# A two-layer graph network: one-pass projection in the head, 64 one-hot entries instead of 56, fewer semaphore counts on TensorE

## The chip, the cores and the metric

One core of a Trainium2 chip runs the whole program. The metric is the device time of one execution in microseconds (us); the time of a kernel is the median over its runs. Engines are named as in the profile: PE (matmul; PEld its weight loads), DVE (vector), ACT (scalar), POOL (gather and scatter descriptors), SP (most other DMAs; SPq is its queue).

## The reference

Two graph layers over 3125 nodes with 64 features and 100000 edges, sorted by destination, each followed by a layer norm of x plus the layer's output.

```python
# layer 0: h1..h4 = x @ W[type of node] + b[type of node]
w5e = edge_feat @ W5[edge_type] + b5[edge_type]
num = sum(h3[dst] * (h4[src] + w5e), axis=-1)
score = softmax((num / 4)[:, None], axis=-1)[:, 0]     # over one element
msg = score[:, None] * (h2[src] + w5e)
out = h1 + segment_sum(msg, dst)
# layer 1, with f = the normed result
m = relu(f[src] + edge_feats @ We + be) + 1e-7
a = segment_softmax(m, dst)
out = (f + segment_sum(m * a, dst)) @ Wm + bm
```

## The kernel before

Nodes lie in 25 tiles (NT) of 125 (NP). Edges are padded to 98 chunks (CHUNKS); a chunk holds 512 edges of the first half of the list and 512 of the second, one on partitions 0 to 63, the other on 64 to 127. Since edges are sorted by destination, sums over a destination are scans along the edges, and the last edge of each node is read afterwards by a gather.

The program is written out by hand, one instruction stream for each engine, ordered by semaphores; nothing schedules it. Its stages are: the head (0 to 164 us), the loop over chunks of layer 0, "stage 0" (to 976), a layer norm, the loop of layer 1 (from 1017), and a tail.

**Head.** POOL gathers 25 found rows of `dst` (L597) from which DVE finds each node's first and last edge (L1145). PE makes the projections: x stands in `x_typed`, one copy for each node type with the other type's columns zero, and each tile takes two matmuls. First h2 and h4 of all tiles (L851, 128 columns, four banks of PSUM), then h1 and h3 (L858). ACT copies them to `H` (L686, L689). SP writes columns h2 and h4 to the table `d_h24` in DRAM (L444). Then POOL gathers the source rows of the first eight chunks (L619; the ring has eight places), and scatters h3 of the 25 tiles to `d_inj` (L641), which had to be zeroed by 28 DMAs (L427, L455, L460). SP corrects one row (L499), loads `inj` for two chunks (L479), then `x_sb` (L503), `bm`, and from chunk 2 on the inputs of each chunk. A slot load (`load_pick`, L495) stands among these, at a chunk that its unit's first piece decides.

**One-hot entries.** POOL doesn't fetch all source rows. Of a chunk in `PICKED` (56 of 98) one of four row tiles in each half is made by PE: DVE compares slot numbers of the edges with node numbers (`one_hot0`, L1203), and PE multiplies the table of nodes, split in three bf16 parts (`table0`), by the resulting one-hot matrices (L897). Two picked chunks are a unit; a unit takes 25 node tiles, so 25 one-hots on DVE and 75 matmuls of 512 columns on PE; ACT copies the result. POOL then issues six gathers for such a chunk instead of eight. Pieces of this work (`PIECES`) are dealt out: the first PICK_LEAD units in two pieces each ahead of the loop, the others about 6.9 tiles an iteration. DVE builds one piece more than the ones ahead before its loop begins.

**Stage 0.** An iteration on PE is a piece, `project0` of the next chunk (L906, L879/L884), `turn_inj` (L919), `numerator` (L934), `difference` (again L879/L884), `turn_prob` (L943) and `turn_run` (L952) of earlier chunks. DVE masks the edge features (L1221), scans h3 along the edges (L1230), multiplies (L1238), reduces the score (L1209), takes the maximum and the sum over the softmax's one element (L1212, L1243), and scans the messages (L1260). POOL's gathers of chunk c wait for `q2_ready` of chunk c-8, which PE raises in `difference`.

**Layer 1** has the same frame: 588 gathers (L629), one-hots (L995), and the transposes `turn1`.

Of the kernel before, what the change touches and what calls it, by code (L numbers as in the profile page):

```python
# [25 lines left out]
C = 64  # L26
# [26 lines left out]
FIRST = 6 * NP  # L53
# [15 lines left out]
PICK_LEAD = 3  # L69
PICK_RING = 6  # L70
PICKED = sorted([*range(0, CHUNKS, 2), 13, 25, 37, 49, 61, 73, 85])
# [4 lines left out]
while PIECES[-1][1] < UNITS * NT:  # L76
    PIECES.append((PIECES[-1][1], min(UNITS * NT, PICK_LEAD * NT + round(6.9 * (len(PIECES) - AHEAD_PIECES + 1)))))


def gnn_program(nc, t, out):  # L80
# [3 lines left out]
    with ctx:  # L84
# [121 lines left out]
        top, total, inv = ([sb(f"{n}{s}", [P, TILES, 2]) for s in range(2)] for n in ("top", "total", "inv"))  # L206
# [63 lines left out]
        bank = [pb(f"bank{b}", CH) for b in range(4)]  # L270
        q_sum = [wide[0][:, s * CH:(s + 1) * CH] for s in range(2)]
# [20 lines left out]
        masked, q4_ready, q2_ready, injT = sems("masked"), sems("q4_ready"), sems("q2_ready"), sems("injT")  # L292
        keep_copied, q2_copied, h3_ready, prod_ready = sems("keep_copied"), sems("q2_copied"), sems("h3_ready"), sems("prod_ready")
        num_ready, score_ready, diff_ready = sems("num_ready"), sems("score_ready"), sems("diff_ready")
# [3 lines left out]
        run_ready, runT, staged, stored = sems("run_ready"), sems("runT"), sems("staged"), sems("stored")  # L298
# [93 lines left out]
        row_piece = {7: 0}  # L392
        scatter_piece = {0: 1, 9: 2, 18: 3}
# [6 lines left out]
        def _(sp):  # L400
# [39 lines left out]
            of_node = d_h24.rearrange("(i p) c -> p i c", i=NT)  # L440
            for i, k in ((0, 10), (10, 19), (19, NT)):
                sp.wait_ge(s_sel, k)
                for a, b in ((0, WHOLE), (WHOLE, NP)):
                    sp.dma_start(of_node[a:b, i:k, :], H[a:b, i:k, C:3 * C]).then_inc(s_h24, 16)  # L444
# [11 lines left out]
            sp.wait_ge(s_slots, 48)  # L456
            for u in range(SLOTS):
                sp.dma_start(slots_of_unit(u), rows_of_unit(u)).then_inc(slots_in[u], 16)
# [31 lines left out]
            sp.wait_ge(s_injzero, 16 * ZEROS)  # L490
            sp.dma_start(idx[:, RING:CHUNKS, :], all_idx[:, RING:CHUNKS, :]).then_inc(s_idx[1], 16)

            def load_pick(u):
                sp.wait_ge(hot_ready[0], last_piece(u - SLOTS) + 1)
                sp.dma_start(slots_of_unit(u), rows_of_unit(u)).then_inc(slots_in[u % SLOTS], 16)  # L495

# [82 lines left out]
        def _(pool):  # L579
# [4 lines left out]
            pool.iota(pick_i[:, :], pattern=[[NP, NT]], base=0, channel_multiplier=1).then_inc(s_iota, 1)  # L584
# [83 lines left out]
            for i in range(NT):  # L668
                pool.indirect_dma_start(out=H_all[:, i, 0:2 * C], out_offset=None, in_=d_run1,  # L669
# [4 lines left out]
        def _(act):  # L674
# [9 lines left out]
            for i in range(NT):  # L684
                act.wait_ge(s_proj, i + 1)
                act.activation(H[:, i, C:3 * C], bank[i % 4][0:NP, 0:2 * C], ACT.Copy).then_inc(s_sel, 1)  # L686
            for i in range(NT):
                act.wait_ge(s_proj, NT + i + 1)
                act.activation(H[:, i, :].rearrange("p (q c) -> p q c", q=4)[:, 0::3, :],  # L689
                               bank[(NT + i) % 4][0:NP, 0:2 * C].rearrange("p (q c) -> p q c", q=2), ACT.Copy).then_inc(s_sel, 1)  # L690
            act.wait_ge(s_sel, 2 * NT)
# [804 lines left out]
```

## Time and profile before

| | us |
|---|---|
| median of 3 runs | 1823.45 (1823.18 to 1826.03) |
| profiled execution | 1825.17 |
| its span | 1823.3 |
| busy PE / DVE / POOL / ACT | 1598.6 / 1626.9 / 1320.7 / 792.6 |
| mean granted TensorE clock | 0.947 |

The span runs from the first to the last instruction of the profiled execution, and 1.87 us lie outside it. Busy times are sums over the whole span, so they don't tell which engine sets the pace in which stage. In a timeline row the bracket gives the idle time of the engine just before, and what ended it; a row without one follows the row above without a gap. The starts of matmuls are recorded, their ends are modelled: distances between starts tell more than durations.

### The profile page before, as it was taken

Reading aid. Unit: us, or ns where it says so; the run is one execution under the profiler, and the core shown is the slowest. Engines: PE = TensorE matmul, PEld = TensorE weight load, DVE = VectorE, ACT = ScalarE, POOL = GpSimd, SP = SyncE. Lnnn points to the kernel's source line nnn. Section 1 sums busy time; section 2 is a strip of 40 time slices with the busy share of each in tenths; the row PEclk is TensorE's granted clock in tenths of the full one; section 3 lists DMA queues with packets and bytes.
Section 4 is the critical chain, followed back from the end, with each engine's and each line's share of the span. In section 5 each row is a group of like instructions: output and inputs, shape, how many; then the busy total and the mean of one; then the engine's idle time right before and its main releaser. Section 6 shows DMA issues by size and latency. Waiting matters only on the chain.

```text
span 1823.3 us, 28562 instructions
## 1 busy us (share of the span) xinstructions
PE 1598.6 (88%) x8670; PEld 1004.5 (55%) x8670; DVE 1626.9 (89%) x3312; ACT 792.6 (43%) x1508; POOL 1320.7 (72%) x1377
## 2 busy tenths in 40 slices
PE   6595999999999999999952599999999999999953
PEld 6543666666666666666641255555555555555533
DVE  7542999999999999999977599999999999999986
ACT  4200333333333333333331266666666666666651
POOL 7674777777777777777774677777777777777745
PEclk9897999999999999999985799999999999999965
DMA  9983666566666666666662265566666666666641
GB/s 308 347 240 86 179 170 182 173 179 174 177 185 169 183 170 183 170 185 170 177 179 67 47 175 184 183 185 186 187 187 187 188 185 184 183 184 184 183 149 54
DMA packets 216894, 322.23 MB, mean 177 GB/s; under 512 B 62283, under 2 KB 124292, under 8 KB 216613
## 3 DMA queue, kind: packets, MB, share of 16 engines
q1 hardware_dynamic: 128822, 147.60, 27.9%
q0 software_dynamic: 44016, 70.01, 17.1%
q10 hardware_dynamic: 43904, 102.79, 15.0%
q8 instruction: 71, 1.16, 0.3%
q14 instruction: 81, 0.66, 0.1%
HBM read 186.98 MB, written 133.22 MB: 176 GB/s over the span
## 4 chain that ended last, share of the span: by engine, by line
POOL 42%; PE 39%; issue 14%; DMA 2%; DVE 2%; ACT 1%; SPq 0%; ACTq 0%; POOLq 0%; DVEq 0%
POOL rows L629 31%; PE wide L897 20%; POOL block L619 6%; PE wide L906 4%; PE wide L879 4%; PE bank L952 2%; PE bank L934 2%; PE bank L919 2%; PE bank L943 2%; POOL rows L619 1%; POOL typed L651 1%; POOL d_inj L641 1%; PE bank L851 1%; PE wide L884 1%; POOL H L669 1%
## 5 line engine op out<-in xcount | busy, mean ns | idle before, releaser
L629 POOL DMA_INDIRECT rows<-d_x,idx x588 | 557.3, 948 | 186.3 <-issue 178.9
L619 POOL DMA_INDIRECT block<-d_h,idx x496 | 482.3, 972 | 151.2 <-issue 150.9
L995 PE MATMUL wide<-late,ntype_i 125*128 125x512 bf16 x975 | 220.2, 381 | 49.7 <-DVE ntype_i L1343 49.7
L897 PE MATMUL wide<-late,typed 125*128 125x512 bf16 x728 | 220.1, 384 | 18.8 <-DVE late L1203 18.8
L619 POOL DMA_INDIRECT rows<-d_h,idx x176 | 168.2, 956 | 78.5 <-issue 52.7
L995 PE MATMUL wide<-edge_lists,ntype_i 125*128 125x512 bf16 x936 | 209.9, 379 | 0.0
L897 PE MATMUL wide<-edge_lists,typed 125*128 125x512 bf16 x672 | 199.9, 379 | 0.0
L995 PEld LDWEIGHTS wide<-late,ntype_i 125*128 125x128 bf16 x975 | 96.0, 99 | 155.7 <-DVE ntype_i L1343 50.1
L1230 DVE TENSOR_TENSOR_SCAN h3d<-keep,h3d,bank 128x512 f32<-128x512 bf16 x98 | 125.1, 1277 | 50.8 <-PE bank L919 38.4
L718 ACT ACTIVATE q_sb<-wide 128x512 f32<-128x512 f32 x98 | 58.4, 596 | 244.3 <-PE wide L884 159.2
L995 PEld LDWEIGHTS wide<-edge_lists,ntype_i 125*128 125x128 bf16 x936 | 91.9, 98 | 100.2
L799 ACT ACTIVATE bank<-prob_wide 128x512 f32<-128x512 f32 x98 | 58.9, 602 | 196.2 <-DVE block L1383 194.1
L897 PE MATMUL wide<-late,ntype_i 125*128 125x512 bf16 x364 | 139.6, 384 | 0.0
L712 ACT ACTIVATE keep_late<-keep 128x512 bf16<-128x512 bf16 x98 | 61.7, 629 | 165.5 <-DVE run L1260 165.5
L1203 DVE TENSOR_SCALAR late<-msg,pick_of 125x512 bf16<-125x512 f16 x364 | 115.8, 382 | 17.7 <-PE wide L897 17.6
L1358 DVE TENSOR_TENSOR_SCAN h3d<-bank,h3d,keep 128x511 f32<-128x511 f32 x98 | 125.5, 1281 | 3.5
L1260 DVE TENSOR_TENSOR_SCAN run<-keep_late,run,bank 128x512 f32<-128x512 bf16 x98 | 125.4, 1280 | 3.5
L897 PE MATMUL wide<-edge_lists,ntype_i 125*128 125x512 bf16 x336 | 127.3, 379 | 0.0
L1378 DVE TENSOR_TENSOR_SCAN block<-bank,block 128x512 f32<-128x512 f32 x98 | 124.3, 1269 | 2.6 <-ACT bank L799 2.6
L897 PEld LDWEIGHTS wide<-late,typed 125*128 125x128 bf16 x728 | 72.4, 100 | 96.7 <-issue 23.0
L1383 DVE TENSOR_TENSOR_SCAN block<-bank,block,run 128x512 f32<-128x512 f32 x98 | 122.8, 1253 | 0.0
L1006 PE MATMUL wide<-ident,block 128*128 128x128 f32 x784 | 114.7, 290 | 8.9 <-ACT block L812 7.9
(226 smaller groups left out, 3336.6 us busy)
## 6 DMA issues: line engine op xcount, KB each, us to landing
d_run<-block ACTq DMA_DIRECT2D x98, 512.0 KB
d_inj<-zeros SPq DMA_DIRECT2D x28, 896.0 KB, 15.2
inj<-d_inj SPq DMA_DIRECT2D x98, 256.0 KB
d_run<-stage ACTq DMA_DIRECT2D x98, 256.0 KB
feat<-in_ea16x3T SPq DMA_DIRECT2D x196, 96.0 KB
types<-d_type SPq DMA_DIRECT2D x196, 64.0 KB
keep<-d_keep SPq DMA_DIRECT2D x196, 64.0 KB
keep<-d_pen SPq DMA_DIRECT2D x196, 64.0 KB
```

Of the source, the lines that this page charges most:

```text
L619: pool.indirect_dma_start(out=ring[c % RING][:, j, h, :], out_offset=None, in_=d_h24, in_offset=bass.IndirectOffsetOnAxis(ap=idx[:, c, at: ...
L629: pool.indirect_dma_start(out=rows1[c % RING1][:, j, h, :], out_offset=None, in_=d_x1, in_offset=bass.IndirectOffsetOnAxis(ap=idx[:, c, at ...
L879: ins = pe.matmul(q_sum[s][:, j:CH:TILES], rows[j][:, which:4 * C:2], ident[:, :], is_transpose=True, start=False, stop=True, skip_group_c ...
L897: ins = pe.matmul(p_pick[s][:, 0:cols], table0[n][:, k, :], hot0[b][:, k - b * KT, 0:cols], start=(k == 0 and n == 0), stop=(k == NT - 1 a ...
L995: ins = pe.matmul(p_hot[s], table[q][:, SPLIT * k:SPLIT * (k + 1), :].rearrange("p b c -> p (b c)"), hot[s][:, k, :], start=(k == 0 and q ...
L1006: ins = pe.matmul(p_out1[:, q * CH + j * P:q * CH + (j + 1) * P], src[:, j:CH:TILES], ident[:, :], is_transpose=True, start=True, stop=True)
L1203: ins = dve.tensor_scalar(hot0[b][:, k - b * KT, 0:cols], pick_slots[u % SLOTS][0:NP, 0:cols], pick_of[:, k:k + 1], None, ALU.is_equal)
L1230: dve.tensor_tensor_scan(h3d[s][:, :], keep[s][:, :], p_inj[:, :], h3d[1 - s][:, CH - 1:CH], ALU.mult, ALU.add).then_inc(h3_ready[s], 1)
L1260: dve.tensor_tensor_scan(run[s][:, :], keep_late[s][:, :], p_prob[:, :], run[1 - s][:, CH - 1:CH], ALU.mult, ALU.add).then_inc(run_ready[s ...
L1358: dve.tensor_tensor_scan(before[s][:, 1:CH], p_m[c % 3][:, 0:CH - 1], keep[s][:, 1:CH], before[s][:, 0:1], ALU.max, ALU.add).then_inc(befo ...
L1378: dve.tensor_tensor_scan(run_s[s][:, :], p_decay[:, :], expm[s][:, :], run_s[1 - s][:, CH - 1:CH], ALU.mult, ALU.add).then_inc(s_run[s], 1)
L1383: dve.tensor_tensor_scan(run_n[s][:, :], p_decay[:, :], mexp[s][:, :], run_n[1 - s][:, CH - 1:CH], ALU.mult, ALU.add).then_inc(n_run[s], 1)
```

## The change

The change has five parts.

1. `PICKED` grows to 64 chunks, so 32 units. Five units instead of three are made ahead of the loop (ten pieces), and the loop takes 7.3 tiles a piece.
2. The head is rebuilt. One pass of 25 tiles makes all four projections, 256 columns a matmul, two tiles in a bank, over all eight banks of PSUM (`p_proj`); ACT makes 13 copies and itself issues the writes of `d_h24`. `x_typed` is laid out so that tile i holds the nodes p * 25 + i. SP's order changes with it: slot loads first, then weights and zeros. POOL's found-row gathers wait for the projection at the 13th and 20th.
3. DVE's two subtractions that split the table in parts (L1190, L1192) move forward, the first into the loop over found rows.
4. Maximum and sum over the softmax's one element are dropped; the score and its exponential stand in their place.
5. Semaphores of PE (`q4_ready`, `num_ready`, `runT`) are dropped. Who waited for them waits for a later count of PE; in layer 1 the two transposes of a chunk raise one count. `turn_run` stands before `turn_prob`.

```diff
-PICK_LEAD = 3
+PICK_LEAD = 5
-PICKED = sorted([*range(0, CHUNKS, 2), 13, 25, 37, 49, 61, 73, 85])
+PICKED = sorted([*range(0, CHUNKS, 2), *range(11, CHUNKS - 2, 6)])
...
-        top, total, inv = ([sb(f"{n}{s}", [P, TILES, 2]) for s in range(2)] for n in ("top", "total", "inv"))
+        top, total = ([b[:, :, :, :] for b in of] for of in (score, expo))
...
+        p_proj = [b[0:NP, n * CH:(n + 1) * CH] for b, cols in ((wide[0], 2 * CH), (wide[1], 2 * CH), *((b, CH) for b in bank))
+                  for n in range(cols // CH)]
...
+            for u in range(SLOTS, PICK_LEAD):
+                load_pick(u)
             sp.wait_ge(s_injzero, 16 * ZEROS)
...
-                for u in range(SLOTS, UNITS):
+                for u in range(max(SLOTS, PICK_LEAD), UNITS):
                     if c == max(2, first_piece(u) - AHEAD_PIECES - 3):
                         load_pick(u)
...
+                if i in (12, 19):
+                    pool.wait_ge(s_proj, 4 if i == 12 else 7)
...
+            for n in range(KT):
+                i, k = 2 * n, min(2 * n + 2, NT)
+                act.wait_ge(s_proj, n + 1)
+                act.activation(H[:, i:k, :].rearrange("p i c -> p (i c)"), p_proj[n % len(p_proj)][:, 0:(k - i) * 4 * C], ACT.Copy).then_inc(s_sel, 1)
+                for first, behind in ((0, 10), (10, 20), (20, NT)):
+                    if k == behind:
+                        act.wait_ge(s_sel, n + 1)
+                        for a, b in ((0, WHOLE), (WHOLE, NP)):
+                            act.dma_start(of_node[a:b, first:behind, :], H[a:b, first:behind, C:3 * C]).then_inc(s_h24, 16)
...
             pe.wait_ge(s_w31, 64)
             for i in range(NT):
...
+                for k in range(2):
+                    ins = pe.matmul(p_proj[of % len(p_proj)][:, at:at + 4 * C], x_typed[k][:, i * NP:(i + 1) * NP], w_nodes[:, k, :],
+                                    start=(k == 0), stop=(k == 1))
+                if i % 2 or i == NT - 1:
+                    ins.then_inc(s_proj, 1)
...
-                for work, d in ((project0, 1), (turn_inj, 1), (numerator, 0), (difference, 0), (turn_prob, -1), (turn_run, -2)):
+                for work, d in ((project0, 1), (turn_inj, 1), (numerator, 0), (difference, 0), (turn_run, -2), (turn_prob, -1)):
...
-                dve.wait_ge(num_ready[s], r + 1)
+                dve.wait_ge(q2_ready[s], r + 1)
...
-                dve.tensor_reduce(top[s][:, :, :], score[s][:, :, :, :], AX.X, ALU.max).then_inc(softmax_step[s], 1)
...
-                dve.tensor_reduce(total[s][:, :, :], expo[s][:, :, :, :], AX.X, ALU.add).then_inc(softmax_step[s], 1)
```

DVE where its loop begins: before, with unit 3's slots (`slots_in_3`) as the last that it waits for ahead of the first mask (`featm`):

```order
L1203 TENSOR_SCALAR edge_lists<-msg,pick_of 125x512 [waits picked_1]
L1203 TENSOR_SCALAR edge_lists<-msg,pick_of 125x512 x11
L1203 TENSOR_SCALAR late<-msg,pick_of 125x512 [waits picked_0,slots_in_3]
L1203 TENSOR_SCALAR late<-msg,pick_of 125x512 x6
L1221 SCALAR_TENSOR_TENSOR featm<-types,type_of_row,feat 128x512 [waits feat_in_0]
```

and after, where the places of slots 0 and 1 are used a second time, by units 4 and 5:

```order
L1214 TENSOR_SCALAR late<-msg,pick_of 125x512 [waits picked_0,slots_in_0]
L1214 TENSOR_SCALAR late<-msg,pick_of 125x512 x12
L1214 TENSOR_SCALAR edge_lists<-msg,pick_of 125x512 [waits picked_1]
L1214 TENSOR_SCALAR edge_lists<-msg,pick_of 125x512 x11
L1214 TENSOR_SCALAR late<-msg,pick_of 125x512 [waits picked_0,slots_in_1]
L1214 TENSOR_SCALAR late<-msg,pick_of 125x512 x6
L1230 SCALAR_TENSOR_TENSOR featm<-types,type_of_row,feat 128x512 [waits feat_in_0]
```

The first mask now stands behind a one-hot of unit 5. SP, where that unit's slots are loaded (`msg<-d_pick`); before, the load behind `x_sb` is unit 4's:

```order
L491 DMA idx<-in_src 128x90x8 [waits s_injzero]
L499 DMA d_inj<-fix 1x64 [waits s_inj,s_fix_row]
L479 DMA inj<-d_inj 128x512 [waits s_fixed]
L503 DMA x_sb<-in_x 125x1600
L504 DMA sign<-in_bm 125x64
L495 DMA msg<-d_pick 128x2x256 [waits hot_ready_0]
```

and after, unit 4's ahead of the wait for the zeros, unit 5's and 6's behind `x_sb`:

```order
L492 DMA msg<-d_pick 128x2x256 [waits hot_ready_0]
L497 DMA idx<-in_src 128x90x8 [waits s_injzero]
L501 DMA d_inj<-fix 1x64 [waits s_inj,s_fix_row]
L479 DMA inj<-d_inj 128x512 [waits s_fixed]
L505 DMA x_sb<-in_x 125x1600
L506 DMA sign<-in_bm 125x64
L492 DMA msg<-d_pick 128x512 [waits hot_ready_0]
L492 DMA msg<-d_pick 128x2x256 [waits hot_ready_0]
```

Unit 4's load moved forward past the waits for zeros, scatters and the corrected row; unit 5's stands behind them all. ACT in the head, after (before, 50 copies stand here and the writes of `d_h` are SP's):

```order
L693 ACTIVATE H<-bank 125x512 [waits s_proj] x3
L693 ACTIVATE H<-wide 125x512 [waits s_proj] x2
L698 DMA d_h<-H 112x10x128 [waits s_sel]
L698 DMA d_h<-H 13x10x128
L693 ACTIVATE H<-wide 125x512 [waits s_proj] x2
L693 ACTIVATE H<-bank 125x256 [waits s_proj]
L698 DMA d_h<-H 112x5x128 [waits s_sel]
L698 DMA d_h<-H 13x5x128
L700 ACTIVATE typed<-H 125x3200 [waits s_sel]
```

The writes of the last five tiles stand behind the last copy.

## Rows read from the trace of the kernel before

**Rows 1.** Windows: busy us of PE, PEld, DVE, ACT, POOL; granted clock, DMA share, GB/s.

```profile
17.50:39.50 22.00, 22.00 (x102) 21.73 (x102) 19.74 (x58) 6.65 (x24) 17.34 (x14) 1.00 1.02 381
...
400.00:800.00 400.00, 400.00 (x2331) 262.69 (x2330) 384.78 (x873) 142.89 (x296) 303.68 (x317) 1.00 0.63 176
...
1100.00:1700.00 600.00, 557.56 (x2926) 319.96 (x2924) 594.39 (x1042) 372.11 (x643) 453.61 (x481) 1.00 0.61 185
```

**Rows 2.** Chain that ended last, by engine (part 4 of the page).

```profile
POOL 42%; PE 39%; issue 14%; DMA 2%; DVE 2%; ACT 1%; SPq 0%; ACTq 0%; POOLq 0%; DVEq 0%
```

**Rows 3.** Timeline of PE, one iteration: start, us, line, operands, count.

```profile
408.94 1.02 PE L906 MATMUL wide<-featm,w 128*128 128x512 f32 x2
...
410.14 0.39 PE L884 MATMUL wide<-typed,ident 128*128 128x128 f32 x2
...
410.37 0.60 PE L919 MATMUL bank<-ident,inj 128*128 128x128 f32 x4
...
410.81 0.64 PE L934 MATMUL bank<-ident,prod 128*128 128x128 f32 x4
...
412.68 0.60 PE L897 MATMUL wide<-edge_lists,typed 125*128 125x512 bf16 x2
...
417.22 1.02 PE L906 MATMUL wide<-featm,w 128*128 128x512 f32 x2
```

**Rows 4.** Timeline of PE behind the last piece; in brackets the idle time before.

```profile
900.92 1.02 PE L906 MATMUL wide<-featm,w 128*128 128x512 f32 x2
...
905.76 1.13 PE L906 MATMUL wide<-featm,w 128*128 128x512 f32 x2 [0.93 <-DVE featm L1221]
...
911.79 1.13 PE L906 MATMUL wide<-featm,w 128*128 128x512 f32 x2 [0.72 <-DVE featm L1221]
...
923.47 1.13 PE L879 MATMUL wide<-ident,block 128*128 128x128 f32 x4 [4.53 <-DMA block<-d_h,idx]
...
940.59 1.13 PE L879 MATMUL wide<-ident,block 128*128 128x128 f32 x4 [5.18 <-DMA block<-d_h,idx]
```

**Rows 5.** Timeline of POOL: first early gather, last scatter, restart, last gather, next stage.

```profile
52.63 0.94 POOL L619 DMA_INDIRECT rows<-d_h,idx  x1 [9.52 <-DMA d_h<-H]
...
158.59 0.97 POOL L641 DMA_INDIRECT d_inj<-H,first_i  x1 [0.30 <-issue]
...
175.53 0.98 POOL L619 DMA_INDIRECT rows<-d_h,idx  x1 [15.97 <-PE wide L884]
...
954.28 0.94 POOL L619 DMA_INDIRECT rows<-d_h,idx  x1 [0.30 <-issue]
...
976.15 0.94 POOL L651 DMA_INDIRECT typed<-d_run,last_i  x1 [20.92 <-DMA d_run<-stage]
```

**Rows 6.** Timeline of PE: first one-hot matmuls, and the restart behind inj.

```profile
88.36 1.01 PE L897 MATMUL wide<-late,typed 125*128 125x512 bf16 x2 [18.75 <-DVE late L1203]
...
164.46 1.11 PE L919 MATMUL bank<-ident,inj 128*128 128x128 f32 x4 [18.63 <-DMA inj<-d_inj]
```

**Rows 7.** Groups of PE by line and shape, 0 to 66 us: busy us, mean ns.

```profile
L851 PE MATMUL bank<-w_nodes,typed 65*125 65x128 f32 x100 | 22.0, 421 | 17.5 <-DVE typed L1092 17.5
```

**Rows 8.** Timeline of SP and ACT: the writes of d_h24, the last copy.

```profile
41.17 8.80 SPq L444 DMA_DIRECT2D d_h<-H  x6
...
62.84 0.28 ACT L689 ACTIVATE H<-bank 125x128 f32<-125x128 f32 x1 [0.66 <-PE bank L858]
```

**Rows 9.** Line L495 (slot loads): duration ns min/median/max, first and last start.

```profile
L495 SPq DMA_DIRECT2D msg<-d_pick x24: 394/586/591, 163.5 to 838.3; - x24
...
DMA to landing us min/median/max: 3.7/3.9/11.6
```

**Rows 10.** Timeline of DVE in one iteration.

```profile
405.98 0.16 DVE L1212 TENSOR_REDUCE top<-score 128x8 f32<-128x8 f32 x1
...
408.18 0.14 DVE L1243 TENSOR_REDUCE total<-expo 128x8 f32<-128x8 f32 x1
...
408.68 2.17 DVE L1203 TENSOR_SCALAR edge_lists<-msg,pick_of 125x512 bf16<-125x512 f16 x7
```

More of the change, by code:

```diff
@@ L205, in gnn_program @@
         score, diff, expo, prob = ([sb(f"{n}{s}", [P, TILES, 2, 1]) for s in range(2)] for n in ("score", "diff", "expo", "prob"))
-        top, total, inv = ([sb(f"{n}{s}", [P, TILES, 2]) for s in range(2)] for n in ("top", "total", "inv"))
+        top, total = ([b[:, :, :, :] for b in of] for of in (score, expo))
+        inv = [sb(f"inv{s}", [P, TILES, 2, 1]) for s in range(2)]
         stage0 = [sb(f"stage0_{s}", [P, TILES, 2 * C]) for s in range(2)]
@@ L389, in wait @@
                 eng.wait_ge(semaphore, count)
-        row_piece = {7: 0}
-        scatter_piece = {0: 1, 9: 2, 18: 3}
+        of_node = d_h24.rearrange("(p i) c -> p i c", i=NT)
+        row_piece = {5: 0, 6: 1, 7: 2}
+        scatter_piece = {0: 3, 6: 4, 12: 5, 18: 6}
         def selected_ahead(eng, p):
@@ L438, in _ @@
             sp.dma_start(d_run1[EP:EP + 1, C:2 * C], zeros[0:1, 0:C]).then_inc(s_lists, 16)
[L440 to L444, printed above, removed]
+            sp.wait_ge(s_slots, 48)
+            for u in range(SLOTS):
+                sp.dma_start(slots_of_unit(u), rows_of_unit(u)).then_inc(slots_in[u], 16)
             sp.wait_ge(s_wzero, 2)
@@ L682, in _ @@
                                accum_out=full_rows[:, i:i + 1]).then_inc(s_signs, 1)
[L684 to L691, printed above, removed]
+            for n in range(KT):
[7 more added lines that the diff above has]
+                            act.dma_start(of_node[a:b, first:behind, :], H[a:b, first:behind, C:3 * C]).then_inc(s_h24, 16)
+            act.wait_ge(s_sel, KT)
             act.activation(by_table(table0[0]), H_by_table, ACT.Copy).then_inc(s_rounded, 1)
@@ L933, in numerator @@
                 for j in range(TILES):
-                    ins = pe.matmul(p_num[:, j * P:(j + 1) * P], prod[s][:, j:CH:TILES], ident[:, :], is_transpose=True,
-                                    start=True, stop=True)
-                ins.then_inc(num_ready[s], 1)
+                    pe.matmul(p_num[:, j * P:(j + 1) * P], prod[s][:, j:CH:TILES], ident[:, :], is_transpose=True,
+                              start=True, stop=True)
             def turn_prob(s, r, c):
@@ L1235, in products @@
                 dve.wait_ge(h3_ready[s], r + 1)
-                dve.wait_ge(q4_ready[s], r + 1)
-                wait(dve, num_ready[s], r)
+                if c == CHUNKS - 1:
+                    dve.wait_ge(last_rows, 1)
+                wait(dve, q2_ready[s], r)
                 dve.scalar_tensor_tensor(prod[s][:, :], h3d[s][:, :], 0.25, q_sum[s], ALU.mult, ALU.mult).then_inc(prod_ready[s], 1)
@@ L1258, in message_sums @@
                     dve.wait_ge(run_ready[1 - s], r + s)
-                wait(dve, runT[s], r)
                 dve.tensor_tensor_scan(run[s][:, :], keep_late[s][:, :], p_prob[:, :], run[1 - s][:, CH - 1:CH],
@@ L1374, in sums @@
                 dve.wait_ge(decay_ready[s], r + 1)
-                dve.wait_ge(runT[s], EACH + 2 * r)
+                wait(dve, turned[s], r)
                 if not first:
```

92 lines of the change are left out of this document (45 added, 47 removed).

## The prediction

> **What bounds the kernel now.** I read the windows first, to see which engine is full in which stage. Between 400 and 800 us, inside the loop of the first layer ("stage 0"), PE is busy 400.00 of 400.00 us, DVE 384.78 and POOL 303.68; between 1100 and 1700, in the second layer, PE is busy 557.56 of 600 and DVE 594.39 [rows 1]. The chain of waits names POOL with 42% and PE with 39% [rows 2], so a share of the span doesn't settle the bound; stage 0 has to be opened.
>
> Second, PE's timeline of two iterations of that loop. One starts its projection (L906) at 408.94, the next at 417.22: 8.28 us. From 408.94 to 412.68 run the seven small steps, 3.74 us; then come the one-hot matmuls L897 until 417.22, 4.54 us for 7 node tiles of three matmuls, 0.6486 us a tile [rows 3]. No row names an idle time. So PE sets the pace. As a check: 90 iterations and 618 tiles lie between 164.46, where PE leaves its wait for inj, and 900.92, where the last piece of one-hots ends; 90 x 3.74 + 618 x 0.6486 = 737.4 against 736.5 [rows 4, 6]. Behind the last piece it is DVE that paces (905.76 to 911.79, 6.03 us an iteration), and twice a late gather (waits of 4.53 and 5.18 us) [rows 4].
>
> Third, POOL. From 175.53 to 955.22 it issues 616 gathers, 1.266 us each, which is 8.66 us a chunk and so slower than PE; it starts eight chunks ahead, and the two waits at the end show that this lead is then used up [rows 4, 5]. Stage 0 ends at 976.15 [rows 5].
>
> Fourth, the head: POOL's 56 early gathers can start at 52.63, after the table d_h24 is written; with the 25 scatters behind them they run until 159.56, and PE waits for inj until 164.46 [rows 5, 6]. So the start of the gathers sets the start of the loop.
>
> **The change part by part.** All sums are made in the profiled execution (1825.17 us, its span 1823.3).
>
> *Projection.* Before, 100 records of 128 columns (L851) take 22.00 us, 0.22 each, and then 100 more (L858) follow; only the first set is needed for d_h24 [rows 7]. Now one set of 100 records of 256 columns makes all four tables. The spacing of 0.22 is twice that of the same 128-column type at L884 (410.14 to 410.37 for two, 0.115) [rows 3, 7]. Although the window from 17.5 to 39.5 lists clock 1.00 [rows 1], this is what 1.2 GHz instead of 2.4 GHz gives. I expect the same clock, since the engine does the same work from the same start. At 0.44 a record the set takes 44.0 us and ends near 61.5. From below, at the spacing of L884, it is 23 us.
>
> That LDWEIGHTS are now half as many could shorten it too, but in that window PE is busy 22.00 of 22 us and PEld 21.73 beside it [rows 1]: the loads are covered. The Trainium skill, "TensorE: Matmul & The Clock Gate", Part 3 (The mechanism), says weight loads overlap with running matmuls only where the row group differs; here all use the same rows, so by that rule 100 loads fewer would be some 20 us less of head. The trace contradicts it.
>
> *Writing d_h24.* The last copy of ACT follows PE by 0.66 us and takes 0.28 [rows 8]; it has 256 columns now, so 1.0 us with the lag: 62.5. Two DMAs on ACT's own queue follow, at 1.47 us each (8.80 for six [rows 8]), 65.4, and 2.66 us from the end of the last issue (49.97) to POOL's first gather: 68.1 instead of 52.63. Bounds: issues of 0.4 us as SP's later ones [rows 9] give 66; a landing as slow as 11.6 us, the slowest shown for slot loads [rows 9], gives 75. I take 68, since the same writes stood in the same zero-fill traffic before. The two waits of POOL for the projection in the found-row gathers end before that, and so do the writes of the first 20 tiles.
>
> *From there to the loop.* The 56 gathers and 25 scatters are as before: 106.93 us to 175.0. inj lands 4.90 later: 179.9 [rows 5, 6].
>
> *A wait that moves.* DVE's program now builds eleven pieces before the first mask instead of seven, and the eleventh belongs to unit 5. Its slots are loaded by SP at c == 2, behind the wait for the scatters, the two loads of inj, and x_sb. Such a load stands there in before too (for a unit needed later); it is issued at 163.5 and lands 11.6 us later, the slowest of 24 with a median of 3.9 [rows 9]. Queued behind DVE's waiting instruction are mask, expand and products of chunk 0; for them wait PE's eleventh piece, project0 and everything after, and through q2_ready POOL's chunk 8. So the loop starts at 179.9 - 0.96 + 11.6 + 2.2 (seven one-hots, 2.17 [rows 10]) = 192.7. PE has its ten pieces ready by then: 125 x 0.6486 = 81.1 after 88.36 [rows 6]. Undelayed, the term is a slot load of 3.9: 185.0; if it costs nothing, 179.9.
>
> *64 entries.* Sixteen gathers fewer, 100 node tiles more: 50 ahead (covered by the wait for the scatters), 50 in the loop. The loop has 93 pieces with 675 tiles: 675 x 0.6486 = 437.8, plus 92 x 3.74 + 1.8 for the first = 345.9, together 783.7; the last piece's iteration ends at 976.4. DVE has 7.26 one-hots and two small reductions less per iteration and stays below PE's 8.45. POOL needs 600 x 1.266 = 760 us from about 206 (192.7, two pieces of 4.7 and small steps) and ends at 966, so it no longer holds PE at the end.
>
> *The rest of stage 0.* Before, from the end of the last piece's iteration (900.92 + 3.74) to 976.15: 71.5 us. Now the two gather waits (9.71) go, two of the 6.03 us iterations lie inside the loop (12.06), and the softmax loses two reductions of 0.16 and 0.14 us [rows 10] in some seven iterations (2.1): 47.6. Inside the loop these reductions are hidden by PE. Stage 0 ends at 1024.0 instead of 976.15: +47.8.
>
> *Semaphore counts.* The four transposes L919, the last with an increment, take 0.44 us (410.37 to 410.81), 0.11 each, as the pair before them without one: no price to see, so nothing [rows 3]. Above: DVE and ACT now wait for a later matmul in two places; both have slack inside PE's 8.28 us. Bounds -8 to +4 over 98 chunks. The same skill page, Part 3 (The cost: per-tile semaphore tail), fits 26.3 ns to each increment; with three gone in 98 chunks that would be an estimate of 8 us less.
>
> *Second layer.* Nothing that DVE or POOL issues there changes, DVE is busy 99% [rows 1], and one increment in place of two on PE lies beside it: 0.
>
> Sum: 1825.17 + 47.8 = 1873.0; the median of the runs is 1.72 below the profiled one: 1871.
>
> **Rivals.**
> *POOL paces the loop, and PE's full row is only modelled ends.* For it: the chain's 42% [rows 2], gathers without a gap, and the two waits at the end [rows 4]. Then sixteen gathers save 16 x 1.266 = 20.3, the later start costs 15.5, and the slot wait hides behind POOL's own lead: 1819, faster. It decides only where PE's iteration is under POOL's 8.44 us a chunk (760/90), with room for the slot wait; against it stands 0.6486 a tile without any gap, 8.45 an iteration. 5%.
> *The head runs at 2.4 GHz, or loads were its limit.* Then the projection ends near 40.5, gathers start at 47, and the loop at 171.6: +26.7, 1850. For it: the listed 1.00 [rows 1]. Against: 0.22 spacing over 22 us without a change. 15%.
> *The slot load isn't late*, as its packets overtake x_sb: 7.7 to 12.8 us less, 1859 to 1864. 18%.
> *d_h24 lands late in the zero traffic*: gathers at 75, 1878. 10%.
> *Increments or waits cost something*: 1863 to 1875. 8%.
> *The loop's extra tiles and head cancel against the freed waits, no change*: it needs the 2.4 GHz head, an early slot load and cheap increments at once (26.7 - 10 - 8 = +9), and some more. 4%.
>
> **How the numbers follow.** The likeliest, 40%: 1871, its own range 1862 to 1880. The range 1840 to 1882 takes in the head at full clock with the increments' gain, and the late landing. About 0.2%, 3.6 us, is what a measurement of this kernel can tell from no change. Faster: the first rival and a little for what no row shows, 7%; within: 4%; slower: 89%.
>
> **What would show it.** Projection: records of 256 columns 0.44 apart until about 61; POOL's first gather near 68. Slots: PE idle from about 176 to 192, released by DVE's one-hots, and the load landing 11 us after its issue. Loop: 7-tile iterations still 8.28 us with PE without a gap, 93 of them, and no wait for gathers behind them. Stage 0 ends near 1024, and the rest takes the same 847 us. I am wrong if the iteration itself is shorter, if POOL starts at about 47, or if the second layer gets shorter.

## The result

The changed kernel takes 1884.64 us (median of 9 runs, 1880.00 to 1899.97), the kernel before 1825.11 (10 runs, 1822.88 to 1826.03): a ratio of 1.0349 with an interval of 1.0321 to 1.0377. It is slower, by 59.5 us where 48 were forecast, and 2.6 us outside the stated range. The profiled execution took 1896.16 us (span 1894.3), so it is one of the longer runs; the places below are read in it. The forecast's sum for a profiled execution was 1873.0, and 1896.16 is 23.2 above that; the median is 13.6 above the forecast's 1871.

| | before | forecast | after |
|---|---|---|---|
| projection ends | 62.8 | 61.5 | 60.6 |
| POOL's first early gather | 52.63 | 68.1 | 92.68 |
| PE starts the loop | 164.46 | 192.7 | 211.49 |
| end of the last piece's iteration | 904.7 | 976.4 | 998.8 |
| stage 0 ends | 976.15 | 1024.0 | 1046.62 |
| from there to the span's end | 847.2 | 847.2 | 847.7 |

The chain of waits by engine (it answers to [rows 2]) has PE ahead of POOL now:

```profile
PE 45%; POOL 35%; issue 12%; DMA 4%; DVE 2%; ACT 1%; SPq 0%; ACTq 0%; DVEq 0%; POOLq 0%
```

and in the window from 400 to 800 us, PE is full as in [rows 1], while DVE's 384.78 us have become 365.19:

```profile
400.00:800.00 400.00, 400.00 (x2317) 259.75 (x2315) 365.19 (x767) 139.58 (x291) 301.68 (x315) 1.00 0.62 172
```

POOL's timeline after, the rows that answer to [rows 5] (start, duration, line, operands; in brackets the idle time before):

```profile
92.68 0.94 POOL L623 DMA_INDIRECT rows<-d_h,idx  x1 [43.02 <-DMA d_h<-H]
...
193.19 0.97 POOL L645 DMA_INDIRECT d_inj<-H,first_i  x1 [0.30 <-issue]
...
229.09 0.98 POOL L623 DMA_INDIRECT rows<-d_h,idx  x1 [34.93 <-PE wide L891]
...
992.46 0.94 POOL L623 DMA_INDIRECT rows<-d_h,idx  x1 [0.30 <-issue]
...
1046.62 0.94 POOL L655 DMA_INDIRECT typed<-d_run,last_i  x1 [53.21 <-DMA d_run<-stage]
```

The first gather waited 43.02 us for d_h24, where it had waited 9.52. From the first gather to the end of the last scatter it is 101.5 us (194.16 - 92.68) against 106.93, since DVE's two subtractions were over before these late gathers began (what they do to a gather is shown with the softmax below). POOL's last gather ends at 993.4, 53 us ahead of the end of stage 0; before it was 20.9. So POOL doesn't end the stage any more.

PE's timeline after: the projection, the restart ([rows 6]), and the loop's last iterations ([rows 4]):

```profile
31.38 13.86 PE L864 MATMUL bank<-w_nodes,typed 65*125 65x256 f32 x32
...
45.03 13.86 PE L864 MATMUL wide<-w_nodes,typed 65*125 65x256 f32 x32
...
58.68 1.91 PE L864 MATMUL bank<-w_nodes,typed 65*125 65x256 f32 x4
...
211.49 1.03 PE L904 MATMUL wide<-late,typed 125*128 125x512 bf16 x2 [39.63 <-DVE late L1214]
...
989.33 1.02 PE L913 MATMUL wide<-featm,w 128*128 128x512 f32 x2
...
993.07 0.60 PE L904 MATMUL wide<-edge_lists,typed 125*128 125x512 bf16 x2
...
999.86 1.12 PE L913 MATMUL wide<-featm,w 128*128 128x512 f32 x2 [0.93 <-DVE featm L1230]
```

From 31.38 to 45.03 it is 32 records of 256 columns, 0.427 us each, twice the spacing of the 128-column type. The seven small steps still take 3.74 us (989.33 to 993.07). Behind the last piece no wait for a gather is left: the 0.93 us is DVE's mask.

Why d_h24 came late is read in ACT's queue, in SP's and in the DMA queues. ACT issues the last two writes at 61.04, for 1.94 us; SP begins its later zero fills at 51.37, where before they came at 54.59, behind the last write of the table (49.97) [rows 8]. The rows are the changed kernel's ACT and SP, then SP of the kernel before:

```profile
61.04 1.94 ACTq L698 DMA_DIRECT2D d_h<-H  x2
...
51.37 3.31 SPq L458 DMA_DIRECT2D d_inj<-zeros  x4
...
54.59 3.56 SPq L455 DMA_DIRECT2D d_inj<-zeros  x4
```

This is the traffic from 62 to 86 us (queue, packets, MB, share of 16 engines; q10 is ACT's, q1 SP's with the zero fill):

```profile
q1 hardware_dynamic: 1390, 8.82, 92.4%
...
q10 hardware_dynamic: 1390, 0.70, 9.9%
```

1390 packets on the one queue, 1390 on the other. A packet of ACT's is a 512-byte row of the table (0.70 MB / 1390 = 504 bytes on the mean), one of the other queue 6.3 kB on the mean, so while both queues had work the table got 7% of the bytes that moved. The last 15 tiles are 15 x 125 = 1875 rows; at 1390 in 24 us they would take 32 us, an estimate. In the kernel before the whole table was written ahead of the later zero fill, on the same queue, 11 us from its first issue to POOL's first gather.

### The profile page after: what moved, and what is told of

It is laid out like the page before. It is cut to its first block, busy times and chain, and to the rows that moved or that the text cites. A ratio compares the mean times of both kernels' runs of the same rounds, so it can differ in the third digit from the quotient of the medians.

```text
span 1894.3 us, 28783 instructions
## 1 busy us (share of the span) xinstructions
PE 1657.5 (87%) x8886; PEld 1019.5 (54%) x8886; DVE 1633.2 (86%) x3216; ACT 792.1 (42%) x1487; POOL 1305.5 (69%) x1361
## 4 chain that ended last, share of the span: by engine, by line
PE 45%; POOL 35%; issue 12%; DMA 4%; DVE 2%; ACT 1%; SPq 0%; ACTq 0%; DVEq 0%; POOLq 0%
POOL rows L633 29%; PE wide L904 23%; PE wide L913 4%; PE wide L886 4%; PE bank L959 2%; PE bank L942 2%; PE bank L950 2%; PE bank L928 2%; POOL block L623 2%; DMA d_h<-H 2%; PE wide L864 1%; PE wide L891 1%; POOL typed L655 1%; POOL d_inj L645 1%; POOL H L675 1%
## 5 line engine op out<-in xcount | busy, mean ns | idle before, releaser
L623 POOL DMA_INDIRECT block<-d_h,idx x482 | 463.3, 961 | 150.7 <-issue 144.8
L904 PE MATMUL wide<-late,typed 125*128 125x512 bf16 x832 | 251.0, 384 | 48.0 <-DVE late L1214 48.0
L1003 PE MATMUL wide<-late,ntype_i 125*128 125x512 bf16 x975 | 220.4, 381 | 49.7 <-DVE ntype_i L1350 49.7
L904 PE MATMUL wide<-edge_lists,typed 125*128 125x512 bf16 x768 | 228.5, 379 | 0.0
L1003 PE MATMUL wide<-edge_lists,ntype_i 125*128 125x512 bf16 x936 | 209.9, 379 | 0.0
L1214 DVE TENSOR_SCALAR late<-msg,pick_of 125x512 bf16<-125x512 f16 x416 | 131.4, 382 | 72.7 <-DMA msg<-d_pick 50.1
L904 PE MATMUL wide<-late,ntype_i 125*128 125x512 bf16 x416 | 159.2, 383 | 0.0
L904 PEld LDWEIGHTS wide<-late,typed 125*128 125x128 bf16 x832 | 81.9, 99 | 138.2 <-DVE late L1214 40.1
L904 PE MATMUL wide<-edge_lists,ntype_i 125*128 125x512 bf16 x384 | 145.5, 379 | 0.0
L1214 DVE TENSOR_SCALAR edge_lists<-msg,pick_of 125x512 bf16<-125x512 f16 x384 | 122.0, 382 | 14.4 <-PE wide L904 14.4
```

Of the source, the lines that this page charges most:

```text
L623: pool.indirect_dma_start(out=ring[c % RING][:, j, h, :], out_offset=None, in_=d_h24, in_offset=bass.IndirectOffsetOnAxis(ap=idx[:, c, at: ...
L904: ins = pe.matmul(p_pick[s][:, 0:cols], table0[n][:, k, :], hot0[b][:, k - b * KT, 0:cols], start=(k == 0 and n == 0), stop=(k == NT - 1 a ...
L1003: ins = pe.matmul(p_hot[s], table[q][:, SPLIT * k:SPLIT * (k + 1), :].rearrange("p b c -> p (b c)"), hot[s][:, k, :], start=(k == 0 and q ...
L1214: ins = dve.tensor_scalar(hot0[b][:, k - b * KT, 0:cols], pick_slots[u % SLOTS][0:NP, 0:cols], pick_of[:, k:k + 1], None, ALU.is_equal)
```

## The experiments

Two groups: kernels made from the changed one (a_...), and from the kernel before (b_..., c_..., d_...). In every kernel the profiled stretch is read at the same places as above. Kernels before, run beside them, had medians of 1824.05 to 1825.41.

### The zero fill held back

```diff
+            sp.wait_ge(s_h24, 16 * 6)
             for z in range(ZEROS_EARLY, ZEROS_NEXT):
                 sp.dma_start(flat[z], zeros[:, :]).then_inc(s_injzero, 16)
```

> The changed kernel, with SP waiting for d_h24 before it issues the 21 later zero fills. Theory 1 (the table's 512-byte packets take turns with the zero fill's 7168-byte packets on every DMA engine): with the fills held back the last piece lands about 3 us after its issue, POOL's first gather comes at 64 to 68 us instead of 92.7, and the time falls by 25 us against the changed kernel's profiled execution (1896.2), to about 1871. Theory 2 (ACT's own queue, or the new node order of the table, makes the write slow): first gather still near 90, time unchanged.

Measured: 1871.76 us (4 runs, 1870.29 to 1875.61), ratio 1.0267 (1.025 to 1.0285). POOL in its timeline:

```profile
64.84 0.94 POOL L624 DMA_INDIRECT rows<-d_h,idx  x1 [15.00 <-DMA d_h<-H]
...
203.71 0.98 POOL L624 DMA_INDIRECT rows<-d_h,idx  x1 [32.31 <-PE wide L892]
...
1021.28 0.94 POOL L656 DMA_INDIRECT typed<-d_run,last_i  x1 [53.25 <-DMA d_run<-stage]
```

The first gather comes 27.8 us earlier than in the changed kernel, with ACT's queue and the new node order left as they are. Stage 0 ends 25.3 us earlier, and the profiled execution is 25.1 us shorter; the median falls by half as much, 12.9. Theory 2 falls: the zero fill made the table late. That the two queues took turns is read from the equal counts of packets, which are equal in shorter stretches too (583 and 583 from 66 to 76 us, 571 and 571 from 76 to 86). The runs also lie within 5.3 us, not 20, which fits a landing that depends on how far the fills had got; what made the changed kernel's runs differ by 20 us stays open, and with it how late the table lands in a run of the median's length.

### Unit 5's slots early

```diff
-            for u in range(SLOTS, PICK_LEAD):
+            for u in range(SLOTS, PICK_LEAD + 1):
                 load_pick(u)
...
-                for u in range(max(SLOTS, PICK_LEAD), UNITS):
+                for u in range(max(SLOTS, PICK_LEAD + 1), UNITS):
```

In the changed kernel DVE waited for this load (issue on SP, then DVE's timeline):

```profile
198.09 0.83 SPq L492 DMA_DIRECT2D msg<-d_pick  x2
...
209.51 1.93 DVE L1214 TENSOR_SCALAR late<-msg,pick_of 125x512 bf16<-125x512 f16 x7 [50.08 <-DMA msg<-d_pick]
```

> As the run before, and unit 5's slots are loaded early, beside unit 4's, not behind x_sb. Theory (the loop's start waits for this load, 11.4 us in the changed kernel, and for seven one-hots): PE restarts when inj lands and the time falls by another 11 to 14 us, to about 1858. Rival (another load of the same queue is late then, or POOL holds the loop's start): no more than 4 us.

Measured: 1854.62 us (4 runs, 1852.41 to 1855.89), 17.1 below the run before, somewhat more than expected. POOL's restart shows it whole:

```profile
186.33 0.98 POOL L624 DMA_INDIRECT rows<-d_h,idx  x1 [14.92 <-PE wide L892]
```

It moves from 203.71 to 186.33, 17.4 us: the late landing, the seven one-hots behind it, and PE's slow first piece go together. In the changed kernel that piece takes 6.77 us (211.49 to 218.26) instead of 4.54: the granted clock is 0.50 (1.2 GHz) while PE stands idle from 175 to 211 us, 0.66 on the mean from 211 to 218.4, and 1.00 (2.4 GHz) behind that. The term is right, and 3 us more than the 11 to 14 expected.

### The new head with the old 56 entries

```diff
-PICK_LEAD = 5
+PICK_LEAD = 3
-PICKED = sorted([*range(0, CHUNKS, 2), *range(11, CHUNKS - 2, 6)])
+PICKED = sorted([*range(0, CHUNKS, 2), 13, 25, 37, 49, 61, 73, 85])
...
-    PIECES.append((PIECES[-1][1], min(UNITS * NT, PICK_LEAD * NT + round(7.3 * ...
+    PIECES.append((PIECES[-1][1], min(UNITS * NT, PICK_LEAD * NT + round(6.9 * ...
```

The zero fill is held back as in the first run.

> The changed kernel with the 56 entries, the three units ahead and the 6.9 tiles of before, and the fills held back as in the first run: the new head, softmax and semaphore counts alone. Theory (PE sets the pace of stage 0): from the landing of inj to the end of stage 0 it takes 805 to 812 us, as before (811.7), instead of some 850; about 1830 to 1836. Rival (POOL sets the pace): 16 gathers more cost 20 us against the second run, about 1878.

Measured: 1841.45 us (4 runs, 1840.67 to 1842.23). PE's restart behind inj, a wait for a gather near the end, and the end of stage 0 on POOL:

```profile
176.50 1.11 PE L929 MATMUL bank<-ident,inj 128*128 128x128 f32 x4 [31.04 <-DMA inj<-d_inj]
...
956.69 1.13 PE L887 MATMUL wide<-ident,block 128*128 128x128 f32 x4 [5.61 <-DMA block<-d_h,idx]
...
992.05 0.94 POOL L656 DMA_INDIRECT typed<-d_run,last_i  x1 [19.32 <-DMA d_run<-stage]
```

From inj to the end of stage 0 it is 815.6 us, 4 more than before (811.7) and outside the 805 to 812 expected; the time missed its range by 5 us. The waits for gathers are back. Dropping the softmax reductions costs as much in a kernel that POOL ends (below), and is part of this one. Against the run with 64 entries and early slots it is 13.2 us faster. The 64 entries cost time even where their slot load costs none. What is left, 16.9 us over the kernel before, is mostly the head: inj lets PE restart 12.0 us later than before [rows 6], even with the fills held back. And POOL is the one that ends the stage with 56 entries: the two engines lie so close that each change moves the bound from one to the other.

### A warm TensorE ahead of the projection

```diff
+            pe.wait_ge(s_zeros, 1)
+            idle = zeros[:, :].bitcast(bf16)
+            for n in range(50):
+                pe.matmul(bank[3][:, :], idle[:, 0:P], idle[:, P:P + CH], start=True, stop=True)
             pe.wait_ge(s_w24, 32)
```

on top of the held-back zero fill and unit 5's early slots, with the 64 entries.

> As the second run, and PE runs 50 bf16 matmuls of 512 columns on zeros between 3 and 17 us, whose result nobody uses. Theory (the projection ran at 1.2 GHz because PE stood idle ahead of it): records of 256 columns start 0.21 apart instead of 0.43, the projection ends near 39 instead of 60, POOL's first gather comes at 50 (the found rows then hold it), and the time falls to 1835 to 1842. Rival (the spacing belongs to this f32 type of matmul with 65 rows, or the clock falls again): 0.43 as before, and the time of the second run.

Measured: 1852.70 us (4 runs, 1851.42 to 1854.78), 1.9 below the run without it, whose runs overlap with these; the expectation of 1835 to 1842 missed. PE's timeline:

```profile
2.80 13.10 PE L859 MATMUL bank<-zeros 128*128 128x512 bf16 x49 [2.80 <-DVE zeros L1083]
...
17.77 5.42 PE L869 MATMUL wide<-w_nodes,typed 65*125 65x256 f32 x24 [1.88 <-DVE typed L1107]
...
27.13 3.78 PE L869 MATMUL wide<-w_nodes,typed 65*125 65x256 f32 x8 [3.94 <-DVE typed L1107]
...
30.70 13.86 PE L869 MATMUL bank<-w_nodes,typed 65*125 65x256 f32 x32
```

The first 24 records take 5.42 us, 0.226 each where it was 0.43: the spacing isn't the type's. Then PE waits 3.94 us for DVE, which hasn't made the rest of `x_typed` yet, and the records behind that wait are 0.43 apart again, to the end. The granted clock goes with it: 1.00 from 17 to 24.5 us, 0.50 from 25 to 60. So the clock theory holds. The clock fell while PE waited; that it would have stayed up without the wait isn't shown, and in kernels further down it fell without one. The first gather came at 63.59 where 50 was expected.

### 64 entries in the old head

`PICKED`, `PICK_LEAD`, the tiles a piece and SP's slot loads as in the change; all else as before.

> The kernel before with the 64 entries alone: five units ahead, 7.3 tiles a piece, unit 5's slots behind x_sb as in the change; head, softmax and semaphores as before. Theory (PE sets the pace of the loop, and its start waits for unit 5's slots): PE restarts near 177 us instead of 164.5, and the time is 1855 to 1864. Rival (POOL sets the pace): sixteen gathers fewer, 1805 to 1812.

Measured: 1863.42 us (4 runs, 1861.66 to 1863.61), ratio 1.0202 (1.0185 to 1.0219). POOL's restart and the end of stage 0:

```profile
191.50 0.99 POOL L621 DMA_INDIRECT rows<-d_h,idx  x1 [33.77 <-PE wide L886]
...
1012.41 0.95 POOL L653 DMA_INDIRECT typed<-d_run,last_i  x1 [56.29 <-DMA d_run<-stage]
```

The entries alone make 38 of the 59.5 us. Nothing of it is the head, since POOL's first gather comes at 50.88 here. With [rows 5]: the restart 16 us later, the end 36.3.

### Softmax and semaphore counts alone

Parts 4 and 5 of the change on the kernel before.

> The kernel before with the softmax reductions dropped and the semaphore counts merged, in both layers, and nothing else. Theory (no price of a count to see; the reductions lie beside PE, POOL ends the stage): 1821 to 1825, no change to tell. Rival (each count costs 26 ns of TensorE): some 8 us less, 1816.

Measured: 1829.07 us (10 runs, 1827.08 to 1832.72), ratio 1.0023 (1.0013 to 1.0033): slower by 0.2%, 3.7 us, which neither theory expected. Then the softmax alone:

```diff
-                dve.tensor_reduce(top[s][:, :, :], score[s][:, :, :, :], AX.X, ALU.max).then_inc(softmax_step[s], 1)
...
-                dve.tensor_reduce(total[s][:, :, :], expo[s][:, :, :, :], AX.X, ALU.add).then_inc(softmax_step[s], 1)
```

> The kernel before with the two reductions of the softmax dropped, nothing else. Theory (the 0.3 us of DVE a chunk lie beside PE, and POOL ends the stage): 1822 to 1826, the same. Rival (the 3.7 us that softmax and semaphores cost together come from DVE's new phase against POOL's gathers): 1827 to 1830; then the gathers of stage 0 take about 970 ns on the mean instead of 963.

Measured: 1828.11 us (11 runs, 1826.68 to 1829.53), ratio 1.0023 (1.0014 to 1.0032). So dropping two small instructions of each chunk made the kernel slower by 4 us, and the semaphore counts on top of it change nothing that can be told. The groups of POOL from 190 to 950 us (count, busy, mean ns, idle before), first of the kernel before:

```profile
L619 POOL DMA_INDIRECT block<-d_h,idx x454 | 437.2, 963 | 138.4 <-issue 138.1 <-PE wide L879 0.3
```

and of the kernel without the reductions:

```profile
L620 POOL DMA_INDIRECT block<-d_h,idx x454 | 440.4, 970 | 138.4 <-issue 137.5 <-PE wide L880 0.9
```

A gather takes 970 ns instead of 963. Over the 616 gathers from the restart on, POOL's last one starts at 959.75 instead of 954.28 though the restart was 1.1 us earlier. The work of POOL is the same; only DVE's instructions beside it have other phases. All kernels here with 56 to 60 entries agree: these gathers take 961 to 965 ns on the mean in the three that keep the reductions, and 969 to 972 in the six that drop them (with 64 entries 958 to 964, dropped or not). That DVE's phase is what does it is argued from this, not shown. That the two engines disturb each other is seen in the head of before, in POOL's and DVE's timelines:

```profile
75.10 3.55 POOL L619 DMA_INDIRECT block<-d_h,idx  x1 [0.30 <-issue]
...
81.45 3.63 POOL L619 DMA_INDIRECT block<-d_h,idx  x1 [0.30 <-issue]
...
74.35 3.49 DVE L1190 TENSOR_TENSOR typed<-H,typed 125x3200 f32<-125x3200 f32 x1
...
80.77 3.49 DVE L1192 TENSOR_TENSOR ntype_i<-typed 125x3200 bf16<-125x3200 f32 x1 [2.94 <-ACT typed L695]
```

A gather that begins while DVE subtracts ends 0.8 us behind the subtraction, 3.55 and 3.63 us long where others take 0.94. Which of DVE's instructions in the loop lengthens the gathers wasn't tried.

### 58 and 60 entries

On the run with both merges, 58 entries, four units ahead, unit 4's slots early; the loop keeps 625 tiles.

```diff
-PICK_LEAD = 3
+PICK_LEAD = 4
-PICKED = sorted([*range(0, CHUNKS, 2), 13, 25, 37, 49, 61, 73, 85])
+PICKED = sorted([*range(0, CHUNKS, 2), 13, 23, 33, 43, 53, 63, 73, 83, 91])
```

> The run before, with 58 entries (29 units), four units ahead in place of three so that the loop's tiles stay 625, and units 4's slots loaded early. Theory (in the kernel before POOL is the one that ends stage 0, by some 10 us of gather waits behind the last piece, and PE has room ahead of the loop for one unit): four gathers fewer, 5 us less than the run before, about 1817; PE's waits for gathers at the end shrink by as much. Rival (PE sets the end already with 56): no change or slower.

Measured: 1824.65 us (10 runs, 1820.86 to 1826.06), ratio 0.9998 (0.9988 to 1.0007). Against the run it is built on it is 4.4 faster, as expected; the time itself isn't, since that run was slower than expected. PE's three waits of over 3 us for gathers behind the last piece (3.35, 5.11, 5.68) have become two (3.33, 5.55). So POOL's end is worth about 1.1 us a gather, as long as PE has idle time ahead of the loop to take the tiles.

The next run has 60 entries and a faster head, whose diff stands with the last version below.

> As the run before with 60 entries and five units ahead (625 tiles in the loop again), PE kept warm up to the projection by 50 matmuls on zeros and x_typed made in three steps instead of two, and only 2 of the 28 zero fills ahead of the writes of d_h24 instead of 7. Theory (clock and zero fill set the start of POOL's early gathers): L851's records 0.11 apart, POOL's first gather near 45 instead of 52.6, inj some 8 us earlier, and 1803 to 1812. Rival (the warmed clock falls again in the first wait of PE, or the found-row gathers or the one-hots hold the loop's start): first gather at 50 or later, 1815 to 1822.

Measured: 1821.02 us (6 runs, 1819.04 to 1823.45), ratio 0.9972 (0.9959 to 0.9984). PE in the head, POOL's first gather and its restart:

```profile
16.75 11.17 PE L862 MATMUL bank<-w_nodes,typed 65*125 65x128 f32 x98
...
27.76 23.60 PE L869 MATMUL bank<-w_nodes,typed 65*125 65x128 f32 x100
...
43.03 0.95 POOL L623 DMA_INDIRECT rows<-d_h,idx  x1 [2.06 <-DMA d_h<-H]
...
173.97 0.99 POOL L623 DMA_INDIRECT rows<-d_h,idx  x1 [23.89 <-PE wide L895]
```

L851's records (here in line 862) are 0.114 apart, with no wait between them, and POOL starts 9.6 us earlier than before. But the restart gains only 1.6 us: PE shows no idle time from its first one-hots at 76.31 to the loop, so five units ahead are one too many, and the loop's start waits for them. The expectation missed for that reason; its rival had named it. The second set (line 869) is 0.23 apart, as L858 was before, and the clock isn't why: it is granted at 1.00 from 28 to 32.5 us and at 0.50 from 33 to 51, and the distance stays the same through both. That the set's strided operands make it is likely, not shown. PE is busy in all of both stretches, so here the clock fell without a wait.

### The version that beats both

The kernel before, with softmax and semaphores left alone, 58 entries and four units ahead, and this head:

```diff
-ZEROS_EARLY = 7
+ZEROS_EARLY = 2
...
-                if i * NP in (0, FIRST):
-                    pe.wait_ge(s_typed, 4 if i else 2)
+                if i in (0, 6, 12):
+                    pe.wait_ge(s_typed, 2 + i // 3)
...
-            typed_features(FIRST, N_NODES)
+            typed_features(FIRST, 2 * FIRST)
+            typed_features(2 * FIRST, N_NODES)
```

with the 50 matmuls on zeros and the early slot load as above.

> The kernel before, softmax and semaphores as they were, with the faster head of the 60-entry run (PE kept warm, x_typed in three steps, 2 early zero fills), 58 entries, four units ahead and unit 4's slots early. Theory (in the 60-entry run the five units ahead, not inj, held the loop's start; with four it starts when inj lands, near 155, and POOL's gathers go on near 166 and end the stage): 1810 to 1816. Rival (another part of the head holds the loop's start): 1817 to 1821.

Measured: 1810.93 us (5 runs, 1809.71 to 1812.39), ratio 0.9931 (0.9917 to 0.9944): 13 us faster than the kernel before and 74 faster than the changed one. POOL's first gather, restart and the end of stage 0:

```profile
43.10 0.94 POOL L621 DMA_INDIRECT rows<-d_h,idx  x1 [1.98 <-DMA d_h<-H]
...
165.12 0.98 POOL L621 DMA_INDIRECT rows<-d_h,idx  x1 [15.41 <-PE wide L890]
...
961.04 0.94 POOL L653 DMA_INDIRECT typed<-d_run,last_i  x1 [21.90 <-DMA d_run<-stage]
```

The restart comes 10.4 us earlier than in [rows 5] and the end 15.1. The 58 entries are worth some 4 us by the run above; the warming, the third step of `x_typed` and the fewer early fills come together, and what each is worth wasn't tried apart. POOL's gathers from 190 to 950 us:

```profile
L621 POOL DMA_INDIRECT block<-d_h,idx x443 | 425.8, 961 | 135.0 <-issue 134.4 <-PE wide L890 0.3 <-PE wide L885 0.3
```

The next kernel is this one with 60 entries and still four units ahead.

> As the run before with 60 entries, still four units ahead, 7.1 tiles a piece (650 in the loop). Theory (POOL and PE then end the stage together): 4 gathers less on POOL, 16 us more on PE, which has them to spare: 1807 to 1814, up to 5 us below the run before. Rival (PE ends the stage already): 1815 to 1825, above the run before, and no wait for gathers behind the last piece.

Measured: 1824.79 us (11 runs, 1821.90 to 1828.48), ratio 1.001 (1.000 to 1.0019). The expectation of 1807 to 1814 missed, and its rival held. POOL's last gather and the end of stage 0:

```profile
937.05 0.95 POOL L621 DMA_INDIRECT rows<-d_h,idx  x1 [0.30 <-issue]
...
974.73 0.94 POOL L653 DMA_INDIRECT typed<-d_run,last_i  x1 [36.73 <-DMA d_run<-stage]
```

POOL is done 1.2 us earlier than with 58, but stage 0 ends 37.7 us behind it instead of 22.8, and no wait for a gather is left: PE ends the stage. The 25 tiles more in the loop are 16 us of PE's work (25 x 0.6486), the kernel is 13.9 us slower, and there was no room for them. This is the changed kernel's loss in small.

Last, the version with 58 entries, with the softmax and the semaphore counts of the change:

> As d_58 with the softmax reductions dropped and the semaphore counts merged as in the change. Theory (their price is that of stretched gathers, as on the kernel before): 2 to 5 us above d_58. Rival (their price there was chance): within 2 us of d_58.

Measured: 1814.65 us (5 runs, 1811.09 to 1817.44), 3.7 above the same kernel without the merges. In its profiled execution the head differs too:

```profile
17.35 19.62 PE L862 MATMUL bank<-w_nodes,typed 65*125 65x128 f32 x100 [2.10 <-DVE typed L1104]
```

PE waited 2.10 us for `x_typed` ahead of the projection, and the records are 0.196 apart on the mean where the kernel without the merges has 0.115: the granted clock is 1.00 from 17.3 to 19.4 us and 0.50 from 19.6 to 36, so most of the warming was lost in this execution; the first gather came 1.7 us later. POOL's gathers from 190 to 950 us:

```profile
L623 POOL DMA_INDIRECT block<-d_h,idx x445 | 431.7, 970 | 135.7 <-issue 135.4 <-PE wide L895 0.3
```

They take 970 ns on the mean, against 961. Both lie in the 3.7 us, which so don't tell the two apart; the price of the softmax part is read from the kernels made from the one before.

## Why the prediction was wrong

*The direction, and that PE paces stage 0: right.* The period of the loop is unchanged (3.74 us of small steps, 0.6486 a tile); from PE's restart to the end of the last piece's iteration it took 787.3 us for 783.7 forecast, 2.2 of the difference being the first piece, which begins at half the clock. The tail took 47.8 for 47.6, and the second layer 847.7 for 847.2. The entries alone cost 38 us in the old head. The rival in which POOL paces is refuted for 64 entries: with sixteen gathers fewer the kernel got slower.

*The projection at 1.2 GHz: right.* 0.427 a record where 0.44 was worked out, and the warmed run shows that it was the clock, though the window listed 1.00 [rows 1]: behind the warmed run's wait the same 0.43 stands beside a granted clock of 0.50. The Trainium skill, "TensorE: Matmul & The Clock Gate", Part 3 (The mechanism), would have had the head shortened by its fewer weight loads; the measured spacing says no.

*The landing of d_h24: the step that failed.* From the end of the last copy, 62.5, I went to 68.1 with the issue and landing durations of the old writes [rows 5, 8], and took as the upper bound the slowest slot load, 75 [rows 9]. It was 92.68. The reason given, that the same writes stood in the same zero-fill traffic before, is false: on SP's one queue the old writes stood ahead of the later fills, and the edit that gave them to ACT's queue let SP issue its fills from 51.37 on. The question "what is on the other queue while this one runs?" wasn't asked; the bound came from a small transfer, not from the rate of many small rows. The rival of a late landing was named, with 10%, but its 75 us and 1878 came from that same bound. The Trainium skill, "DMA: Bandwidth & Descriptors" (Queues, rings and completion order), says that a DMA engine goes round between the queues that have work, a packet at a time. The equal counts of 1390 agree with the turns. By that page a turn is a run of some 9 to 17 descriptors; the trace's own packets are one row of 512 bytes each, and counts that are equal to the packet in stretches of 10 us fit turns of one packet better.

In numbers, in the profiled execution: 24.6 us too late at POOL's first gather, 5.4 given back as the gathers and scatters ran without DVE's subtractions beside them (106.93 forecast, 101.5 measured; with the fills held back, where gathers meet the subtractions again, 106.6), together with the small terms 18.8 at the loop's start, and 3.6 in the loop. With the fills held back stage 0 ends at 1021.28 against 1024.0 forecast, and the kernel takes 1871.76 against 1871. That it comes so close is in part luck: there PE starts the loop at 186.67, 6.0 us ahead of the forecast, and takes 3.3 us more from there to the end of stage 0.

*The slot load: right in place, a little small in size.* It landed 11.4 us after its issue and DVE waited for it; without it 17.1 us go, where the forecast had 12.8 for the load and the one-hots and nothing for the clock that falls meanwhile.

*Softmax: no cost was expected, and in a kernel that POOL ends it costs 4 us.* In the changed kernel none of it is seen: POOL is done 53 us early. *Semaphores: nothing, as the rows read.* The Trainium skill's fit of 26.3 ns an increment ("TensorE: Matmul & The Clock Gate", Part 3, The cost: per-tile semaphore tail) would have made some 8 us for three increments fewer in each of 98 chunks, an estimate. On these matmuls, which start one behind the other, no such gain is seen: the seven small steps of an iteration take 3.74 us before and after, and the kernels with and without the merged counts, both with the softmax part, are 3.7 and 4.1 us slower than the kernel before.

## What to carry to other kernels

Move work from one engine of a loop to another only as far as the receiver shows idle time: two entries more in the loop are 16 us of PE's work (25 tiles) and 5 us of POOL's (4 gathers), so 58 entries gained 4 us where their unit fitted ahead of the loop, and 60 with the same units ahead lost 14. A write that others wait for must not be moved to a queue of its own while a bulk fill runs on another: count the rows of the small one, reckon a packet of the large one beside each, and put the fill behind it. And a clock that is won by warming need not last: in one kernel it fell in a wait, in another while PE was busy throughout, so what has to be fast should stand right behind the warming, without a gap.

## What the runs showed of the hardware

- Two DMA queues with work moved equal numbers of packets, 1390 to 1390 in 24 us, though one carried 8.82 MB and the other 0.70; with the large one held back, the small one's data was there 27.8 us earlier.
- 50 matmuls on zeros ahead of the projection halved the spacing of its f32 records (0.43 to 0.226 for 256 columns, 0.22 to 0.114 for 128); behind a wait of 3.94 us it was 0.43 again, to the projection's end, at a listed clock of 0.50. Without the warming the profile listed 1.00 beside the same 0.43, so there the spacing of a known shape tells the clock and the list doesn't.
- The granted clock can fall while PE is busy: in the kernel with 60 entries and five units ahead it was 1.00 from 28 to 32.5 us and 0.50 from 33 to 51, with f32 matmuls filling both stretches.
- A gather of POOL that began beside a subtraction of DVE (125x3200, f32) took 3.55 and 3.63 us instead of 0.94. In the loop the mean gather went from 963 to 970 ns after two instructions of DVE were taken out, and the whole kernel took 4 us longer.
